# Two convolution stages without loops, with another start and another hand-over

### Which function is being tuned?

```python
def conv_layer(x, w1, b1, w2, b2):          # layers 0, 1 and 3
    out = relu(conv2d_same(x, w1, b1))
    return conv2d_same(out, w2, b2) + x

def layer2(x):                              # no weights; uses the differences of the first image
    x_left = pad(x[..., :W - 1], left by one column)
    xc = x - x_left
    In_max = abs(xc).max()                  # over all images
    x1 = quantize(xc, In_max)               # of the first image, in blocks of 8x8
    r = quantize(fit of 3 coefficients per block, over channels)
    rr = where(loss_sum <= 10, r, x1); rr = where(flat, x1, rr)
    return rr + x_left                      # rr is added to every image

x = layer0(x); x = layer1(x); x = layer2(x); x = layer3(x)
```

### Which lines change?

The loops go: `run_steps` calls the step function 261 times (A) or 259 times (B) with constant indices, on every engine. The semaphore that TensorE incremented at the start of each convolution goes too. The start of A is put in another order: the weights of the first convolution are loaded by themselves, the first input seam comes straight from the input, and masks and biases are waited for later. TensorE multiplies zeros into an output tile ahead of a few convolutions near the start and the end of A and ahead of B, and these convolutions then add to that tile. The first four `left` tiles of B are loaded during Q, into a buffer that takes the place of `raw`.

```diff
-def run_steps(eng, step, groups, n_steps, unroll):
-    at = 0
-    looped = (UNITS - ALONE - 4) // unroll
-    for g in range(groups):
-        for s in range(at, UNITS * g + ALONE):
-            step(s, s, lambda d, r, s=s: (s + d) // r)
-        at = UNITS * g + ALONE
-        with eng.bass.Fori(0, looped, engines=bass.OrderedEngineSet([eng.engine]), hint_back_edge=True) as i:
-            for j in range(at, at + unroll):
-                step(unroll * i + j, j, lambda d, r, j=j: unroll // r * i + (j + d) // r)
-        at += looped * unroll
-    for s in range(at, n_steps):
+LEFT_AHEAD = 4
+def run_steps(step, n_steps):
+    for s in range(n_steps):
         step(s, s, lambda d, r, s=s: (s + d) // r)
...
+def start_from_zero(pe, zeros, ps, rounds):
+    for n in range(rounds):
+        for a in range(2):
+            for c in range(4):
+                pe.matmul(ps[32 * c:32 * c + 32, a, :], zeros[64 * a:64 * a + 64, 0, 0:PAIR],
+                          zeros[64 * a:64 * a + 64, 0, :], start=n == 0, stop=False)
-def conv(pe, begun, weights, ks, ps, first, second):
-    pe.sem_inc(begun, 1)
+def conv(pe, weights, ks, ps, first, second, begin=True):
...
-                                 start=kw == 0, stop=kw == 2)
+                                 start=begin and kw == 0, stop=kw == 2)
...
 # stage A, SyncE
-            for n in range(3):
-                load_halves(sp, n, (1,))
+            sp.dma_start(weights[:, 0:1, :, :, :], weights_d[:, 0:1, :, :, :]).then_inc(first_weights_in, 16)
+            load_halves(sp, 0, (1,))
+            sp.dma_start(weights[:, 1:N_CONV, :, :, :], weights_d[:, 1:N_CONV, :, :, :]).then_inc(params_in, 16)
+            load_halves(sp, 1, (1,))
+            load_halves(sp, 2, (0, 1))
...
 # stage A, GpSimd
+            for u in range(2):
+                for v in range(2):
+                    pool.dma_start(x_seam[64 * u:64 * u + 32, 0, v, MIDDLE], pair_rows(x, 0, u, v, 0)) \
+                        .then_inc(x_seamed[0], 16)
...
 # stage A, TensorE (ahead of the steps; at == 1; first and last units)
+            pe.wait_ge(zeros_ready, 1)
+            start_from_zero(pe, zeros, ps[0], 4)
             pe.wait_ge(ready, N_READY)
+            pe.wait_ge(first_weights_in, 16)
+            pe.wait_ge(x_in[0], 128)
+                if at == 1:
+                    start_from_zero(pe, zeros, ps[3], 3)
+                        if j >= n_units - 3:
+                            start_from_zero(pe, zeros, ps[3], 3)
+                        if j == 0:
+                            start_from_zero(pe, zeros, ps[1], 3)
...
 # stage Q, SyncE, near its end
+            sp.wait_ge(d_ready, NCH)
+            for n in range(LEFT_AHEAD):
+                sp.dma_start(left[:, n, :, MIDDLE], x2[n:n + 1, :, :, :]).then_inc(left_in, 16)
...
 # stage B, TensorE
+            start_from_zero(pe, zeros, ps[0][0], 6)
             pe.wait_ge(ready, N_READY)
...
 # every engine, A and B
-            steps(pe, step)
+            run_steps(step, n_steps)
```

More of the change, by code:

```diff
@@ L35 @@
 MIDDLE = slice(OFF, OFF + W)
-ALONE = 8
 N_CONV = 6
-def run_steps(eng, step, groups, n_steps, unroll):
-    at = 0
-    looped = (UNITS - ALONE - 4) // unroll
-    for g in range(groups):
-        for s in range(at, UNITS * g + ALONE):
-            step(s, s, lambda d, r, s=s: (s + d) // r)
-        at = UNITS * g + ALONE
-        with eng.bass.Fori(0, looped, engines=bass.OrderedEngineSet([eng.engine]), hint_back_edge=True) as i:
-            for j in range(at, at + unroll):
-                step(unroll * i + j, j, lambda d, r, j=j: unroll // r * i + (j + d) // r)
-        at += looped * unroll
-    for s in range(at, n_steps):
+LEFT_AHEAD = 4
+def run_steps(step, n_steps):
+    for s in range(n_steps):
         step(s, s, lambda d, r, s=s: (s + d) // r)
@@ L133, in build_phase_a @@
         ps = [ctx.enter_context(nc.psum_tensor(f"ps{k}", [128, 2, W], F32)) for k in range(4)]
+        first_weights_in = sem("first_weights_in")
         params_in = sem("params_in")
+        params_ready = sem("params_ready")
+        zeros_ready = sem("zeros_ready")
         links_in = sem("links_in")
@@ L139, in build_phase_a @@
         x_seamed = [sem(f"x_seamed{r}") for r in range(XR)]
-        begun = sem("begun")
         pool_begun = sem("pool_begun")
@@ L159, in build_phase_a @@
         block = ctx.enter_context(nc.Block())
-        N_READY = 15
-        def steps(eng, step):
-            run_steps(eng, step, groups, n_steps, 4)
+        N_READY = 12
         def load_halves(eng, n, us):
@@ L175, in _ @@
         def _(sp):
-            sp.dma_start(weights[:, 0:N_CONV, :, :, :], weights_d[:, 0:N_CONV, :, :, :]).then_inc(params_in, 16)
-            sp.dma_start(bias[:, 0:N_CONV], bias_d).then_inc(params_in, 16)
-            sp.dma_start(mask[:, :], mask_d).then_inc(params_in, 16)
             def load(n, at):
@@ L186, in load @@
                     sp.wait_ge(y_ready, n - XR + 1)
+                if at == n_units - 1:
+                    sp.wait_ge(zeros_ready, 1)
                 for u in range(2):
@@ L215, in step @@
                     store_difference(s - 6, at - 6)
-                if at == UNITS + ALONE - 1:
+                if at == UNITS + 7:
                     for r in range(XR):
@@ L221, in step @@
                     load(s + 3, at + 3)
-            steps(sp, step)
+            run_steps(step, n_steps)
             for r in range(XR):
@@ L228, in _ @@
         def _(pool):
-            pool.memset(zeros[:, :, :], 0.0).then_inc(ready, 1)
+            pool.memset(x_seam[:, :, :, OFF - 1:OFF + W + 1:W + 1], 0.0).then_inc(ready, 1)
+            for u in range(2):
+                for v in range(2):
+                    pool.dma_start(x_seam[64 * u:64 * u + 32, 0, v, MIDDLE], pair_rows(x, 0, u, v, 0)) \
+                        .then_inc(x_seamed[0], 16)
             pool.memset(y_seam[:, 0, :, :], 0.0).then_inc(ready, 1)
@@ L233, in _ @@
                 pool.memset(t[:, :, :, OFF - 1:OFF + W + 1:W + 1], 0.0).then_inc(ready, 1)
-            pool.memset(x_seam[:, :, :, OFF - 1:OFF + W + 1:W + 1], 0.0).then_inc(ready, 1)
             pool.memset(ident[:, :], 0.0).then_inc(ident_ready, 1)
             pool.memset(ones[:, :], 1.0).then_inc(ident_ready, 1)
-            pool.wait_ge(ready, N_READY)
             def difference(n, at, rounds):
@@ L259, in input_seam @@
                 for p in range(2):
-                    if at + p < n_units:
+                    if 0 < at + p < n_units:
                         for q in (32 * p, 64 + 32 * p):
@@ L263, in input_seam @@
                                          x_rows[q:q + 32, at % XR, :, MIDDLE]).then_inc(x_seamed[(at + p) % XR], 16)
-            for q in (32, 96):
-                pool.dma_start(x_seam[q:q + 32, 0, :, MIDDLE], zeros[q:q + 32, :, :]).then_inc(x_seamed[0], 16)
             for n in range(2):
                 input_seam(n, n, 1)
+            pool.wait_ge(ready, N_READY)
             pool.wait_ge(ident_ready, 2)
@@ L277, in step @@
                     input_seam(s + 2, at + 2, quot(2 + XR, XR))
-            steps(pool, step)
+            run_steps(step, n_steps)
         @block.tensor
         def _(pe):
+            pe.wait_ge(zeros_ready, 1)
+            start_from_zero(pe, zeros, ps[0], 4)
             pe.wait_ge(ready, N_READY)
+            pe.wait_ge(first_weights_in, 16)
+            pe.wait_ge(x_in[0], 128)
             def step(s, at, quot):
+                if at == 1:
+                    start_from_zero(pe, zeros, ps[3], 3)
                 if at == UNITS:
@@ L292, in step @@
                         pe.wait_ge(h_ready[0], 2 * s)
-                    conv(pe, begun, weights, entries(0, at, n_units), ps[0], x_seam[:, slot, :, :], x_rows[:, slot, :, :]) \
+                    conv(pe, weights, entries(0, at, n_units), ps[0], x_seam[:, slot, :, :], x_rows[:, slot, :, :],
+                         at > 0) \
                         .then_inc(conv_done[0], 1)
@@ L297, in step @@
                     if j < n_units - 1:
-                        pe.wait_ge(h_seamed[1], 2 * n + 4)
                         if j >= 1:
                             pe.wait_ge(o_ready, n)
-                        conv(pe, begun, weights, entries(3, j, n_units), ps[3], h_rows[1][:, j % 2, :, :],
-                             h_seam[1][:, (j + 1) % 2, :, :]).then_inc(conv_done[3], 1)
+                        if j >= n_units - 3:
+                            start_from_zero(pe, zeros, ps[3], 3)
+                        pe.wait_ge(h_seamed[1], 2 * n + 4)
+                        conv(pe, weights, entries(3, j, n_units), ps[3], h_rows[1][:, j % 2, :, :],
+                             h_seam[1][:, (j + 1) % 2, :, :], 0 < j < n_units - 3).then_inc(conv_done[3], 1)
                 if at >= 2 and at - 2 < n_units:
@@ L307, in step @@
                         pe.wait_ge(h_ready[1], 2 * n)
-                    conv(pe, begun, weights, entries(2, j, n_units), ps[2], y_seam[:, j % 2, :, :],
```

(65 more changed lines are left out.)

### What does the profiler show before the change?

One profiled execution on the slowest core, in us unless ns is written; L12 is line 12 of the kernel. 1 busy time (PEld: TensorE's weight loads), 2 busy tenths in 40 slices (PEclk: granted clock), 3 DMA queues, 4 the chain that ended last, 5 costly groups with the idle time before them and its releaser, 6 DMA issues. The chain is left out here.

```text
span 4357.5 us, 183160 instructions
## 1 busy us (share of the span) xinstructions
PE 4196.7 (96%) x74322; PEld 2234.6 (51%) x74322; DVE 3593.4 (82%) x4249; ACT 2333.7 (54%) x2128; POOL 2513.5 (58%) x3373
## 2 busy tenths in 40 slices
PE   8999999999999999999999997775999999999998
PEld 3455666778874334555555674332533333333333
DVE  5777777777777777777777776997999999999998
ACT  4555555555545555555555554554666666666665
POOL 3444444344434444444444441783988999998998
PEclk9999999999999999999999998897999999999999
DMA  5555555555555655555555553456777777777776
GB/s 148 168 162 168 164 166 165 165 167 163 169 159 168 169 153 152 154 150 155 152 152 153 152 154 92 97 116 173 253 252 252 255 252 252 253 252 251 254 250 199
DMA packets 439670, 792.88 MB, mean 182 GB/s; under 512 B 102912, under 2 KB 135680, under 8 KB 439552
## 3 DMA queue, kind: packets, MB, share of 16 engines
q1 hardware_dynamic: 323168, 520.18, 39.0%
q0 software_dynamic: 114624, 268.63, 21.8%
q10 hardware_dynamic: 1760, 2.36, 0.2%
HBM read 353.51 MB, written 301.99 MB: 150 GB/s over the span
## 5 line engine op out<-in xcount | busy, mean ns | idle before, releaser
L101 PE MATMUL ps<-h_rows,weights 64*32 64x512 f32 x12288 | 1548.2, 590 | 8.9 <-DVE h_seam L378 8.6
L101 PE MATMUL ps<-h_seam,weights 64*32 64x512 f32 x12288 | 1439.7, 590 | 0.0
L914 POOL DMA_DIRECT2D out<-ow_b x2040 | 1212.0, 601 | 138.2 <-issue 77.0
L249 POOL TENSOR_TENSOR dw<-ow 128x1024 f32<-128x1024 f32 x256 | 483.5, 1889 | 1246.7 <-DVE ow L394 1246.7
L378 DVE COPY h_seam<-h_rows 32x1024 f32<-32x1024 f32 x1028 | 702.4, 683 | 595.2 <-ACT h_rows L342 579.0
L342 ACT ACTIVATE h_rows<-ps,bias_t 128x1024 f32<-128x1024 f32 x510 | 568.1, 1114 | 824.0 <-PE ps L101 799.8
L101 PEld LDWEIGHTS ps<-h_rows,weights 64*32 64x32 f32 x12288 | 575.9, 106 | 537.3 <-issue 425.3
L262 POOL DMA_DIRECT2D x_seam<-x_rows x1026 | 618.0, 608 | 331.5 <-DMA x_rows<-x_in 308.5
L101 PE MATMUL ps<-x_seam,weights 64*32 64x512 f32 x6168 | 778.8, 592 | 19.0 <-DMA x_seam<-x_rows 14.0
L101 PE MATMUL ps<-y_seam,weights 64*32 64x512 f32 x6168 | 774.7, 589 | 0.9 <-DVE y_seam L378 0.9
L101 PE MATMUL ps_b<-x_seam_b,weights 64*32 64x512 f32 x6168 | 724.4, 590 | 25.3 <-DVE x_seam_b L1054 24.0
(11 more groups left out here) (115 smaller groups left out, 5752.0 us busy)
## 6 DMA issues: line engine op xcount, KB each, us to landing
x_seam<-x_rows POOLq DMA_DIRECT2D x1026, 128.0 KB, 2.8
layer_rows<-ow SPq DMA_DIRECT2D x256, 512.0 KB, 3.2
left<-layer_rows SPq DMA_DIRECT2D x256, 512.0 KB, 4.1
out<-ow_b POOLq DMA_DIRECT2D x2040, 64.0 KB, 2.9
x_rows<-x_in SPq DMA_DIRECT2D x2036, 64.0 KB, 2.3
fit<-layer_rows SPq DMA_DIRECT2D x504, 128.0 KB, 3.9
layer_differences<-dw SPq DMA_DIRECT2D x128, 128.0 KB, 2.9
raw<-layer_differences SPq DMA_DIRECT2D x64, 256.0 KB, 5.9
```

Source lines behind the costliest of these rows:

```text
L101: last = pe.matmul(ps[32 * c:32 * c + 32, a, :], weights[64 * a:64 * a + 64, ks[p], p, kw, :], src[64 * a:64 * a + 64, e, OFF - 1 + kw:OFF ...
L249: pool.tensor_tensor(dw[:, slot, :, :], ow[:, slot, :, MIDDLE], ow[:, slot, :, OFF - 1:OFF + W - 1], ALU.subtract).then_inc(d_ready, 1)
L914: eng.dma_start(pair_rows(out, g, u, v, m + p), ow[q:q + 32, slot, v, :]).then_inc(done, 16)
```

### What were the times without the change?

| what | before |
|---|---|
| time, median of 3 runs | 4359.36 us (4358.73 to 4359.55) |
| the profiled execution | 4359.16 us, span 4357.5 us |
| PE busy | 4196.7 us (96%), 74322 matmuls |
| VectorE busy | 3593.4 us (82%) |
| ScalarE busy | 2333.7 us (54%) |
| GpSimd busy | 2513.5 us (58%) |
| program code moved (queues 8 and 14) | 118 packets, 1.70 MB |
| instructions in the whole span | 183160 |

### What did the forecast say?

The prediction took TensorE to bound both convolution stages, with VectorE pacing the last stage's step. Its terms, 5 + 3 + 3 + 6 + 8 = 25 us, gave 4334 us, with 8 in 10 between 4308 and 4362 us.

### What happened to the run time?

Change in run time: -0.34%.

The changed kernel takes 4343.52 us (median of 7, 4342.35 to 4345.94) against 4358.78 us (median of 7): ratio 0.9966, interval 0.9956 to 0.9976, so 15.3 us or 0.34% faster. The profiled execution took 4345.84 us with a span of 4344.1 us, 13.4 us less than that of before.

The account below looks back on a forecast made before the run.

Parts of the forecast that it names:

- The loops' ends: Between the loops, 1020 to 1520 us: TensorE's 2.8 us of idle goes once no loop ends there, 3 us.
- The price of fetching a longer program: TensorE's several times longer program: 50 waits of 1.4 us for code, about 4404 us; slower by over 0.2%, chance 0.16.
- The start: First 60 us: smaller weight load and first seam straight from memory save 5 us; zero matmuls raise the clock, 3 us.
- The hand-over to the last stage: Ahead of the last stage: earlier tiles and zero matmuls cut TensorE's 24.0 us wait for its seam, 6 us.
- The rate of the last stage: Last stage, 5.20 us a step against 5.11: VectorE paces it, loop-counter arithmetic goes; a third of 23 us, 8 us.

### Why the direction was right and the terms were not

The main cause: TensorE no longer loses time where a hardware loop ends. In the traces of the measured pair, which end 13.4 us apart, the two steps around the end of the first stage's first loop took 25.28 us before and 20.61 us after, so 4.7 us, and 0.8 us more are left of what was won at the last stage's. The hand-over to the last stage gave nearly as much, 5.2 us, and the start 2.5 us. With the loops alone written out in the kernel before, the two steps of the first stage took 20.61 us as well.

With VectorE taken off the path of the last convolution stage (one copy moved to ScalarE in every kernel compared), the effect shows in the time of the whole kernel: with loops it took 4350.81 us and with everything written out and nothing else changed 4341.19 us, 9.6 us less. The other parts of the change stand on top: the new start, the tiles loaded ahead and the dropped semaphore 3.3 us more (4337.91 us; this step is small beside the scatter, since the slowest execution took 4338.62 us and the fastest of the step before it 4338.23 us), and the zero matmuls at the end of the first stage and ahead of the last 5.8 us (4332.07 us). That is 18.7 us in all, of which the changed kernel as it is shows 15.3 us (4358.78 to 4343.52 us). That VectorE's pace of the last stage takes the rest fits the traces of the measured pair, where 1.1 of the 1.5 us won at that stage's loop end are lost again by 4047 us, but no run tries it alone.

Term by term:

- **The loops' ends, forecast 3 us from 2.8 us of idle.** The right mechanism, mis-sized: about 5.5 us in the traces of the measured pair, 9.6 us between the medians with VectorE off the path. Behind the 2.53 us of idle TensorE ran at half its clock (matmuls of 1.06 us for 0.59 us), so the first loop's end in the first stage cost 87 matmuls, 4.6 us. The loop's end in the last stage, 1.3 us idle in the kernel before, was not counted. The other 0.24 us of the 2.8 lie 138 us behind the loop's end and are not the loop's: three kernels with written-out code wait 0.4 or 0.5 us in the same convolution. With loops on TensorE alone, the other four engines written out and the copy moved, the kernel took 4347.1 us, so 5.9 of the 9.6 us come with TensorE's own program, or 6.5 of 7.4 us by the steps around the two ends in the traces. No code block was moved for TensorE from 130 to 1280 us while the loop ran, and one was at 1287 to 1290 us in the gap; that its late arrival is the gap fits the trace and was not tried by itself. The Trainium skill, "Runtime: NRT & Kernel Launch", section "Instruction fetch mechanics", says that code is fetched in order in 16 KiB blocks ahead of its use and that a taken branch to code outside the blocks at hand breaks this. The trace agrees in the block (9.65 MB in 589 transfers, 16.4 KB each); here it is the end of a loop that shows the gap, which the section does not speak of.
- **The price of fetching a longer program, feared as 50 waits and 70 us.** It did not come: with 9.65 MB of code in place of 1.47 MB, TensorE shows no wait put down to issue in the changed kernel's trace, and from 60 to 120 us it starts 1128 matmuls, as before. The largest such wait in any trace with written-out code is 0.5 us.
- **The start, forecast 5 us for the earlier seam and 3 us for the clock.** This step failed: the first convolution did start 6.8 us earlier (7.18 for 13.98 us), but the second then waited 7.3 us for the next unit's seam and started only 1.65 us earlier; 2.5 us were left from 45 us on. Of the first wait's 14.0 us a part was taken off without asking what came next. The clock over 20 to 60 us rose from 0.91 to 0.93 only.
- **The hand-over to the last stage, forecast 6 us for tiles loaded ahead and zero matmuls.** About right in size: 5.2 us in the traces. Leaving out the late zeros alone cost 5.8 us between medians with VectorE off the path, and 4.3 us between the spans of two traces. They work by the clock, at least in part. The kernel before ran its first convolution of the last stage with matmuls of 1054 ns in the median, the changed one with 589 ns; without the zeros they are slow again. The zeros near the end of the first stage do the same for its last convolution (medians of 967 and 589 ns). What the tiles loaded ahead give is not shown: from the last convolution of the first stage to the first of the last it took 328.4 us before and 325.4 us after, but 325.0 to 328.4 us in the six traces without these tiles ahead.
- **The rate of the last stage, forecast 8 us from loop arithmetic on VectorE.** This step was wrong. VectorE was rightly read as the pacer, but what fills its step is its own six operations, with loops or without: 11067 matmuls in 600 us before, 11087 after. The rest of VectorE's time, where the arithmetic was to lie, was 15.2 of these 600 us with the loops and 14.7 without: gaps of some 0.03 us between operations. With one copy of about 0.7 us taken off VectorE the step fell to 5.15 us and the changed kernel to 4332.07 us. The full rate was read too high as well, as 5.11 us for two convolutions from a stretch of 60 us; over 500 us of the first stage it is 5.15 us (9319 matmuls), with loops and without.

Here are the operations of one step on VectorE's timeline of the changed kernel, start and length in us; the view shows no idle time between them, and 5.18 us after the first row the same operation starts again:

```profile
3449.63 1.28 DVE L1096 SCALAR_TENSOR_TENSOR ow_b<-ps_b,bias_t,x_rows_b 128x1024 f32<-128x1024 f32 x1
3450.83 1.22 DVE L1058 TENSOR_TENSOR x_rows_b<-left,fit 128x1024 f32<-128x1024 f32 x1
3451.96 1.39 DVE L1084 COPY h_seam_b<-h_rows_b 32x1024 f32<-32x1024 f32 x2
3453.38 1.40 DVE L1071 COPY x_seam_b<-x_rows_b 32x1024 f32<-32x1024 f32 x2
3454.81 1.28 DVE L1096 SCALAR_TENSOR_TENSOR ow_b<-ps_b,bias_t,x_rows_b 128x1024 f32<-128x1024 f32 x1
```

The forecast of 25 us was too high because of the start (8 for 2.5 us) and this rate (8 for nothing); the loops' ends, under-counted (3 for 5.5 us), made up for part of it. That 4334 us came within 10 us of the measured time is thus in part luck, from errors of both signs; the range, 4308 to 4362 us, was wide enough to hold no gain at all.

One thing must be said against an easy reading. In the kernel before as it is, with VectorE pacing, the loops written out alone gave no gain at all: 4360.85 us against 4358.3 us. Two traces of that one kernel show where it went. At the sixth step of the last stage they lead the kernel before by 6.05 and 5.69 us; the execution of 4352.3 us span then had steps of 5.20 us and kept its lead, and the one of 4358.1 us had 5.22 us and lost it, by VectorE's copies into h_seam_b of 692 and 700 ns in the mean. All but one of 19 executions were of the longer kind, while the kernel before ran at 5.19 us a step in its trace. What sets the pace stays open, and so does whether written-out code has a part in it. That the late zeros cost 11 us when left out of the changed kernel (4354.87 us), but 5.8 us with VectorE off the path, would fit the same two paces; no slower execution of that kernel was traced.

### What carries over to other kernels?

Count matmuls in equal stretches around a loop's end, or compare the starts of the same operation in two traces: the idle time shown there is less than the loss, as the clock may fall behind it. Written-out code of 9.65 MB cost TensorE no wait over 0.5 us in any trace, and a few zero products ahead of a stage pay when the first real ones would run at half the clock. But before pricing what another engine's program saves, ask whether its own operations fill the step; if so, the gain lies in moving one of them away, which here gave 11.4 us (4343.52 to 4332.07 us), almost as much as the whole change.

### What was unexpected of the hardware?

- The end of one and the same loop, the first stage's first, cost between nothing and 2.6 us of idle. With TensorE's loops put back into the changed kernel, where its code lies elsewhere, this end showed no gap, though a code block was fetched there too, and neither did the first loop's end in the last stage; that stage's second loop, which ends without a gap in the kernel before, showed 1.3 us. Why is not settled.
- An idle stretch of 2.53 us was followed by the lower clock; one of 1.29 us in the last stage was not (clock 1.00 over 3600 to 3640 us).
- One kernel, the loops written out alone, has two traced executions 5.8 us apart (4354.39 and 4360.17 us), and of VectorE's operations in the last stage only one differs: a copy, made twice a step, that takes 8 ns more in the mean.
